# Self attention in float32r parts with heads in the array's halves, causal block zeroed by GpSimd; four slots of probabilities in cross attention

## The chip, the cores and the metric

The kernel runs on one core of a Trainium2 chip. The metric is the device time of one launch in microseconds (us), lower is better. A profile of one execution lies beside the timed runs. In names of engines, PE is TensorE (PEld its loads of weights), DVE VectorE, ACT ScalarE, POOL GpSimd, SP the engine that issues most DMAs.

## What is computed

```python
# B=8 batches, S=512 rows, D=256, 16 heads of 16; ctx has 1601 keys
def xattn(query, ctx, mask, W_q, b_q, W_k, b_k, W_v, b_v, W_o, b_o):
    q, k, v = heads(query @ W_q.T + b_q), heads(ctx @ W_k.T + b_k), heads(ctx @ W_v.T + b_v)
    scores = where(mask, einsum('bhqd,bhkd->bhqk', q, k) / sqrt(16), -1e9)
    return merge(softmax(scores) @ v) @ W_o.T + b_o

def ffn(x, ...):
    h = rms(x, n1_w)
    q, k, v = rms(heads(h @ wq.T), qn_w), rms(heads(h @ wk.T), kn_w), heads(h @ wv.T)
    scores = einsum('bhqd,bhkd->bhqk', q, k) / 4, and -inf above the diagonal (causal)
    ao = merge(softmax(scores) @ v) @ wo.T;  ao[:, :, :64] = 0
    x = x + ao
    # then four experts, weighted by the two best of a gate, also with columns 0:64 zeroed
    return x + moe(rms(x, n2_w))

x = x + xattn(layernorm(x), ctx, mask, ...)
x = x + ffn(layernorm(x), ...)
```

## The kernel before

Five stages run one after the other over all eight batches, with a barrier between: preparation (projections for cross attention), cross attention (`cross_phase`), the stage that makes self attention's queries, keys and values (`self_inputs_phase`, "inputs"), self attention (`self_phase`), and the experts. Within a stage each engine has a program written out by hand, and semaphores tie them. What is passed in PSUM goes through rings of banks of 128x512 float32: the writer's `acquire` waits until a bank was released, the reader's `take` until it is full, and each ring is used strictly in turn. So the order in which an engine's program lists its work is the order in which it is done.

**Both attentions** work on groups of four heads, four groups a batch, 32 in all. A head's keys and queries lie as "stacks": rows are parts of the numbers (a high part and what it leaves), so that products of parts add up to full precision, and columns are the 512 rows or the keys. For each step j, which is a tile of 128 keys, and each of the four heads, TensorE computes the scores transposed (keys by queries), ScalarE takes the exponential into `probs`, and TensorE multiplies these with the values (`products`), which accumulates over the steps in one bank, `pv`. The row maximum, needed in the exponent, comes from a second computation of the scores the other way round, a group or two ahead: TensorE makes a tile ("chunk"), VectorE takes its maximum (L1042 in cross, L1766 in self), and after a whole group negates them into `neg_nat`; transposes bring them as rows into the query stack (`shift_rows` and `rows_in` in cross, `max_rows` and `rows_in` / `row_in` in self). A row of ones beside them in the key stack makes the score matmul subtract the maximum. At the end of a group `pv` is copied to `o_t` (L998 by ScalarE in cross, L1821 by VectorE in self), transposed back (`natural`), divided and stored.

**Cross attention** has 13 steps a group. Its stacks are float32r with 50 rows per head, two heads in the two halves of the array's rows (0 to 63 and 64 to 127). A score (L855) stands beside a chunk of the other half (L840). ScalarE's exponential of step j (L1018) writes slot `step % 2` of `probs`, and before it comes `act.wait_ge(pv_done, step + 1)`; `pv_done` starts at 2 and grows by one with each step's products (L892).

**Inputs**: each batch is normalised, projected to queries and keys (ScalarE copies them to `qk`), squared and summed by head (L1473, L1477), raised to the power -1/2 by GpSimd (L1246), multiplied in by VectorE, and split in three bf16 parts, which stand in six blocks of 16 columns per head in `q_nat` and `k_nat`. The split alternates: ScalarE casts (L242), GpSimd (queries) or VectorE (keys) subtracts (L255), and ScalarE copies a part to its other blocks (L246). TensorE transposes them, two heads to a bank of bf16, ScalarE (L1364) copies six of eight banks and VectorE two to the stacks, which go to DRAM.

**Self attention** has four steps a group; step j needs only queries from 128 j on, and maxima of row tile tt only 128 (tt + 1) keys. A score is a matmul of 99 rows (L1710) followed by one of `causal_k` against an identity (L1713), which adds a large negative number above the diagonal in the first 128 columns. Maxima (L1637) add `causal_q` in VectorE's own instruction. Which maxima stand in which step is said by `self_side_work`. There are four score banks and three for maxima, two slots of `probs`, and two of VectorE's unused output `junk`. At the stage's start ScalarE casts the experts' weights to `w_hi` and GpSimd subtracts them into `w_lo` (L1624), eight pieces.

## Time and profile before

| | us |
|---|---|
| median of 3 timed runs | 3133.93 |
| lowest, highest | 3130.89, 3141.12 |
| the profiled execution's own time | 3131.76 |
| its span in the trace | 3130.1 |
| PE, DVE, ACT, POOL busy | 2748.4, 2043.3, 1756.9, 320.1 |

All rows read from the trace are of that one profiled execution. Busy time doesn't hold register and semaphore instructions. In the table of stages in the section of rows, the column PEclk is the clock that TensorE was granted, as a share of 2.4 GHz: 1.00 is 2.4 GHz and 0.50 is 1.2 GHz. The stages end, in us from the start of the span, at about 341, 1,602, 1,977, 2,422 and 3,130.

### The profile page before, as it was taken

The page shows a single profiled execution, that of the slowest core. Times are in us where ns is not written, and L with a number is a line of the kernel's source. Part 1 is how long each engine was busy: PE and PEld are TensorE (multiplying, and loading weights), DVE is VectorE, ACT ScalarE, POOL GpSimd, SP SyncE. Part 2 cuts the span into 40 slices and gives each one's busy share as a digit, 9 for nine tenths or more (in the row PEclk, how much of TensorE's full clock was granted, in tenths as well). Part 3 has the DMA queues.
Part 4 walks back from the last instruction along what each step waited for, and adds up shares of the span by engine and source line. Part 5 has one row for each costly group of instructions (what it writes and reads, how often), then busy time and mean ns, then how long its engine had stood idle before and what let it go on. Part 6 is the DMA issues. An engine that isn't in the chain of part 4 may idle for free. (4 is left out here: it accounts for less than half of the span.)

```text
span 3130.1 us, 50035 instructions
## 1 busy us (share of the span) xinstructions
PE 2748.4 (88%) x16582; PEld 1577.9 (50%) x16582; DVE 2043.3 (65%) x4877; ACT 1756.9 (56%) x3180; POOL 320.1 (10%) x144
## 2 busy tenths in 40 slices
PE   5888799999999999999976675588888899999999
PEld 4666433333333333333334554344443788887887
DVE  3454788888888888888417776578777433333332
ACT  3544177777777787777734667555565122222222
POOL 2111100000000000000006777200000000000000
PEclk9999699999999999999967887799999899999999
DMA  5878913333333333332016443433334000000000
GB/s 215 316 291 291 259 33 66 67 67 73 61 61 61 61 61 61 67 67 63 4 36 208 146 137 102 111 84 82 86 81 103 21 27 27 27 27 27 25 3 14
DMA packets 113718, 283.30 MB, mean 91 GB/s; under 512 B 43843, under 2 KB 70515, under 8 KB 109555
## 3 DMA queue, kind: packets, MB, share of 16 engines
q1 hardware_dynamic: 108531, 266.23, 31.4%
q0 software_dynamic: 5008, 14.96, 1.5%
q8 instruction: 78, 1.28, 0.2%
q14 instruction: 101, 0.83, 0.1%
HBM read 165.30 MB, written 113.34 MB: 89 GB/s over the span
## 5 line engine op out<-in xcount | busy, mean ns | idle before, releaser
L1042 DVE TENSOR_REDUCE cross_mx<-psum 128x1 f32<-128x512 f32 x1536 | 966.2, 684 | 118.0 <-PE psum L840 103.4
L1018 ACT ACTIVATE cross_probs<-psum 128x512 f32<-128x512 f32 (+1 forms) x1664 | 859.8, 602 | 258.0 <-PE psum L892 242.4
L855 PE MATMUL psum<-cross_q_stack,cross_k_stack 50*128 50x512 f32 (+1 forms) x1248 | 536.0, 480 | 19.1 <-ACT cross_probs L1018 9.5
L840 PE MATMUL psum<-cross_k_stack,cross_q_stack 50*128 50x512 f32 (+1 forms) x1536 | 541.6, 429 | 0.4 <-DVE cross_mx L1042 0.4
L855 PEld LDWEIGHTS psum<-cross_q_stack,cross_k_stack 50*128 50x128 f32 (+1 forms) x1248 | 208.2, 183 | 482.7 <-ACT cross_probs L1018 387.7
L2045 ACT ACTIVATE expert_h<-psum 128x512 f32<-128x512 f32 x192 | 114.9, 599 | 444.7 <-PE psum L1971 444.6
L892 PE MATMUL psum<-cross_probs,cross_v_aug 128*17 128x512 f32 (+1 forms) x2496 | 339.4, 617 | 0.0
L1766 DVE CUSTOM_DVE_ANT_0 self_junk<-psum,causal_q 128x128 bf16<-128x128 f32 (+3 forms) x534 | 244.3, 487 | 65.5 <-PE psum L1637 28.9
L1749 ACT ACTIVATE self_probs<-psum 128x256 f32<-128x256 f32 (+3 forms) x512 | 196.4, 440 | 121.2 <-PE psum L1713 118.9
L840 PEld LDWEIGHTS psum<-cross_k_stack,cross_q_stack 50*128 50x128 f32 x1536 | 244.0, 188 | 8.5 <-DVE cross_mx L1042 7.0
L840 PE MATMUL psum<-kept_k,kept_q 50*128 50x512 f32 (+1 forms) x512 | 186.5, 455 | 13.1 <-DVEq L1030 12.8
L1637 PE MATMUL psum<-self_k_stack,self_q_stack 96*128 96x128 bf16 (+3 forms) x534 | 164.5, 315 | 36.2 <-DMA self_vs<-scratch_vs 18.8
L1980 PE MATMUL psum<-kept_down_w,expert_h 128*128 128x192 f32 x1024 | 180.1, 335 | 6.4 <-DVE expert_acc L2155 6.2
L855 PE MATMUL psum<-kept_q,kept_k 50*128 50x512 f32 (+1 forms) x416 | 179.5, 476 | 5.8 <-ACT cross_probs L1018 2.8
L1980 PEld LDWEIGHTS psum<-kept_down_w,expert_h 128*128 128x128 f32 x1024 | 173.4, 196 | 10.3 <-DVE expert_acc L2155 8.8
L1246 POOL TENSOR_TENSOR inputs_head_rs<-inputs_head_ms,half 128x64 f32<-128x64 f32 x16 | 168.7, 10546 | 22.5 <-DVE inputs_head_ms L1477 22.5
L1710 PE MATMUL psum<-self_q_stack,self_k_stack 99*128 99x256 bf16 (+3 forms) x512 | 156.0, 310 | 7.4 <-issue 1.9
L855 PEld LDWEIGHTS psum<-kept_q,kept_k 50*128 50x128 f32 (+1 forms) x416 | 70.6, 184 | 156.2 <-ACT cross_probs L1018 126.8
L2155 DVE SCALAR_TENSOR_TENSOR expert_acc<-psum,expert_lg,expert_acc 128x192 f32<-128x192 f32 x128 | 51.9, 416 | 129.8 <-PE psum L1980 129.8
L1969 PE MATMUL psum<-expert_h_hi,kept_w_hi 128*128 128x512 f32 x320 | 128.8, 402 | 7.5 <-DVE expert_h_lo L2166 7.5
L1241 POOL MEMSET inputs_vs<- 128x1088 f32 x1 | 1.0, 1005 | 1263.7 <-POOLq L708 1263.7
L1970 PE MATMUL psum<-expert_h_lo,kept_w_hi 128*128 128x512 f32 x320 | 127.2, 398 | 0.0
(203 smaller groups left out, 4275.2 us busy)
## 6 DMA issues: line engine op xcount, KB each, us to landing
cross_k_stack<-scratch_k SPq DMA_DIRECT2D x144, 200.2 KB, 7.3
scratch_k<-prep_k_part SPq DMA_DIRECT2D x32, 801.0 KB, 8.7
scratch_q<-prep_q_stack SPq DMA_DIRECT2D x8, 2048.0 KB, 13.0
prep_mask_b<-mask POOLq DMA_DIRECT2D x9, 1601.0 KB, 7.1
scratch_v<-prep_v_aug SPq DMA_DIRECT2D x8, 1768.0 KB, 7.0
self_k_stack<-scratch_ks SPq DMA_DIRECT2D x36, 384.0 KB, 4.2
self_q_stack<-scratch_qs SPq DMA_DIRECT2D x36, 384.0 KB, 4.8
prep_ctx_sb<-ctx_t SPq DMA_DIRECT2D x8, 1601.0 KB, 16.1
```

What stands on the lines that cost most here:

```text
L840: last = mm(out, q_stack[g][half(e), r, t * P:(t + 1) * P], k_stack[g][half(e), r, lo:lo + w], start=not masked, stop=True, skip_group_che ...
L855: mm(bank[0:r, :], k_stack[g][half(hh), hh // 2, j * P:j * P + r], q_stack[g][half(hh), hh // 2, :], start=not masked, stop=True, skip_gro ...
L892: last = mm(pv[32 * hh:32 * hh + VW, :], v_aug[g][0:r, j, hh, :], probs[0:r, (g * NKT + j) % 2, hh, :], start=j == 0, stop=j == NKT - 1)
L1018: act.activation(probs[0:r, step % 2, hh, :], bank[0:r, :], ACT.Exp).then_inc(s_sems[1], 1)
L1042: dve.tensor_reduce(mx[:, tt * HG + 2 * pair + e, c:c + 1], bank[:, 0:WIDE], AX.X, ALU.max)\
L1246: pool.tensor_tensor(rs, ms, exponents, ALU.pow).then_inc(sem_out, 1)
L1637: mm(bank[:, 0:w], q_stack[0:PARTS, h, tt * P:(tt + 1) * P], k_stack[0:PARTS, h, 0:w], start=True, stop=True).then_inc(m_sems[0], 1)
L1710: mm(bank[:, 0:S - lo], k_stack[0:ROWS, h, lo:lo + P], q_stack[0:ROWS, h, lo:S], start=True, stop=False)
L1749: act.activation(probs[:, j % 2, hh, 0:S - P * j], bank[:, 0:S - P * j], ACT.Exp)\
L1766: dve.tensor_tensor_reduce(junk[:, (mr.n + mr.before) % 2, 0:w], bank[:, 0:w], causal_q[:, S - w:S], 1.0, -FLT_MAX, ALU.add, ALU.max, mx[: ...
L1969: mm(bank[:, :], high, hi[:, kt, :], start=kt == 0, stop=False)
L1980: last = mm(bank[:, 0:w], src[:, kt, tt * P:(tt + 1) * P], down_w[:, at + kt * w:at + (kt + 1) * w], start=kt == 0, stop=kt == kts - 1)
```

## The change

**Cross attention**: `probs` has four slots instead of two. The wait counts that hang on it change with it; the order of the instructions stays.

```diff
-    PV_STEPS = NG * NKT
+    PV_STEPS, SLOTS = NG * NKT, 4
...
-        probs = sb("probs", [P, 2, HG, S])
+        probs = sb("probs", [P, SLOTS, HG, S])
...
-            act.sem_inc(pv_done, 2)
+            act.sem_inc(pv_done, SLOTS)
...
-                        act.activation(probs[0:r, step % 2, hh, :], bank[0:r, :], ACT.Exp).then_inc(s_sems[1], 1)
+                        act.activation(probs[0:r, step % SLOTS, hh, :], bank[0:r, :], ACT.Exp).then_inc(s_sems[1], 1)
```

**Inputs**: `q_nat` and `k_nat` become float32r with 64 columns per head, of which 50 are used: a high part twice, its rest once, and ones. ScalarE casts once and copies once, VectorE subtracts once for keys and GpSimd once for queries. A bank holds two heads, transposed in float32 and copied as 128x512. GpSimd clears both arrays once at the start. The scratch arrays in DRAM grow from 1.57 to 2.1 MB for keys and for queries and batch.

```diff
-        q_nat, k_nat = sb("q_nat", [P, TT, H, PARTS], BF16), sb("k_nat", [P, TT, H, PARTS], BF16)
+        q_nat, k_nat = sb("q_nat", [P, TT, H, RH], F32R), sb("k_nat", [P, TT, H, RH], F32R)
...
-                for part in range(3):
-                    cast_part(act, k_part, keys[u], K_BLOCKS, part, k_split, b)
+                act.activation(part(k_nat, HI_AT), keys[u], ACT.Copy).then_inc(k_hi_ready, 1)
+                act.wait_ge(k_hi_ready, b + 1)
+                act.activation(part(k_nat, LO_AT), part(k_nat, HI_AT).bitcast(F32), ACT.Copy).then_inc(k_copied, 1)
...
-                        bank = sr.take().bitcast(BF16)
-                        act.activation(dst[:, 2 * pair:2 * pair + 2, :],
-                                       bank[0:PARTS, :].rearrange("p (h n) -> p h n", h=2), ACT.Copy)\
-                            .then_inc(s_sems[1], 1)
+                        bank = sr.take()
+                        act.activation(dst[:, pair, :], bank[:, 0:S], ACT.Copy).then_inc(s_sems[1], 1)
```

On ScalarE, near the end of the stage, the queries of the last batch (`inputs_q_nat`) and the copies of stacks stand like this before:

```order
L242 ACTIVATE inputs_q_nat<-inputs_qk 128x64x16 [waits inputs_queries_ready]
L246 ACTIVATE inputs_q_nat<-inputs_q_nat 128x64x16 [waits inputs_q_cast]
L246 ACTIVATE inputs_q_nat<-inputs_q_nat 128x64x16
L242 ACTIVATE inputs_q_nat<-inputs_qk 128x64x16 [waits inputs_q_left]
L246 ACTIVATE inputs_q_nat<-inputs_q_nat 128x64x16 [waits inputs_q_cast]
L242 ACTIVATE inputs_q_nat<-inputs_qk 128x64x16 [waits inputs_q_left]
L1364 ACTIVATE inputs_k_stack<-psum 96x1024 [waits inputs_s_full,inputs_k_stored]
```

On ScalarE in the same place of the changed kernel:

```order
L1339 ACTIVATE inputs_k_nat<-inputs_qk 128x64x16 [waits inputs_keys_ready]
L1341 ACTIVATE inputs_k_nat<-inputs_k_nat 128x64x16 [waits inputs_k_hi_ready]
L1345 ACTIVATE inputs_q_nat<-inputs_qk 128x64x16 [waits inputs_queries_ready]
L1347 ACTIVATE inputs_q_nat<-inputs_q_nat 128x64x16 [waits inputs_q_hi_ready]
L1325 ACTIVATE inputs_k_stack<-psum 128x512 [waits inputs_s_full,inputs_k_stored]
```

The two waits for `inputs_q_left` (GpSimd's subtractions) are gone from ScalarE's queue, and four of six passes over the queries; the copies follow at once.

**Self attention** is written in the manner of cross attention: stacks of float32r with 50 rows, two heads in the array's halves, a score beside a chunk of the other half, three score banks and four for maxima, four slots of `probs` and four of `junk`. The exponentials of step j + 1 start after those of one head of step j. Row tiles of maxima come widest first, so that a wide score stands beside a chunk of another width (`self_tile(j)` is 3 - j). The matmul of `causal_k` is gone; GpSimd zeroes the part above the diagonal in `probs` instead, once per step, and the products wait for it. Behind each of these selects stands one of 128 pieces of the subtraction of `w_lo`. The output copy to `o_t` moves from VectorE to ScalarE, VectorE's row copy goes to ScalarE too, rows are two instead of three, and the last batch has a variant without maxima of a batch that doesn't exist.

```diff
-            mm(bank[:, 0:S - lo], k_stack[0:ROWS, h, lo:lo + P], q_stack[0:ROWS, h, lo:S],
-               start=True, stop=False)
-            mm(bank[:, 0:P], ident_b, causal_k, start=False, stop=True).then_inc(s_sems[0], 1)
...
+            def score(sr, g, hh, j):
+                lo, bank = P * j, sr.acquire()
+                mm(bank[:, 0:S - lo], k_stack[half(hh), 2 * g + hh // 2, lo:lo + P],
+                   q_stack[half(hh), 2 * g + hh // 2, lo:S], start=True, stop=True).then_inc(s_sems[0], 1)
...
+            for n in range(B * PV_STEPS):
+                group, j = n // TT, n % TT
+                fourth = (0, HG, 2 * HG, 3 * HG + (2 if group < B * NG - 1 else 0))[j]
+                pool.wait_ge(s_sems[1], S_FIRST + group * G_S + fourth + 1 + N_S)
+                pool.affine_select(out=probs[:, j, :, 0:P], in_=probs[:, j, :, 0:P], compare_op=ALU.is_ge, fill=0.0,
+                                   base=0, pattern=[[0, HG], [1, P]], channel_multiplier=-1).then_inc(selected, 1)
+                span = slice(n * piece, (n + 1) * piece)
+                pool.tensor_tensor(w_lo[:, span], w_lo[:, span].bitcast(F32), w_hi[:, span].bitcast(F32), ALU.subtract)\
+                    .then_inc(w_split, 1)
...
+            def products(b, g, j):
+                pe.wait_ge(selected, b * PV_STEPS + (g * TT + j + 1))
```

On TensorE, in a group's step 2, from its last score to the transposes of the new maxima (`psum<-self_k_stack,self_q_stack` is a chunk, `psum<-self_q_stack,self_k_stack` a score, `psum<-self_probs,self_vs` the products of the step before; `s_free` and `m_free` are the releases of score and maxima banks), before:

```order
L1637 MATMUL psum<-self_k_stack,self_q_stack 128x128 [waits self_m_free]
L106 REGISTER_ALU
L1710 MATMUL psum<-self_q_stack,self_k_stack 128x256 [waits self_s_free]
L1713 MATMUL psum<-causal_k,identb 128x128
L1679 MATMUL psum<-self_probs,self_vs 17x384 [waits self_s_free]
L1679 MATMUL psum<-self_probs,self_vs 17x384 x3
L1643 REGISTER_ALU
L106 REGISTER_ALU [waits self_neg_ready]
L1648 MATMUL psum<-identb,self_neg_nat 3x128 [waits self_m_free]
L1648 MATMUL psum<-identb,self_neg_nat 3x128 x3
```

On TensorE, the products of the same step and what stands around them after the change:

```order
L1626 MATMUL psum<-self_q_stack,self_k_stack 128x128 [waits self_s_free]
L100 REGISTER_ALU
L1621 MATMUL psum<-self_k_stack,self_q_stack 128x256 [waits self_m_free]
L1653 REGISTER_ALU
L1658 MATMUL psum<-self_probs,self_vs 17x384 [waits self_selected]
L1658 MATMUL psum<-self_probs,self_vs 17x384 x3
L1631 REGISTER_ALU
L100 REGISTER_ALU [waits self_neg_ready]
L1635 MATMUL psum<-identf,self_neg_nat 128x128 [waits self_s_free]
L1635 MATMUL psum<-identf,self_neg_nat 128x128 x3
```

The products waited for the release of score banks, that is for ScalarE, and now wait for GpSimd's `selected`; they stand behind one pair of the next step instead of behind all four of its scores. The rows' transposes follow in both.

On GpSimd, from the start of self attention, before:

```order
L1624 TENSOR_TENSOR kept_w_lo<-kept_w_lo,kept_w_hi 128x1024 [waits self_w_cast] x4
L1624 TENSOR_TENSOR kept_w_lo<-kept_w_lo,kept_w_hi 128x2048 [waits self_w_cast]
L1624 TENSOR_TENSOR kept_w_lo<-kept_w_lo,kept_w_hi 128x512 [waits self_w_cast]
L1624 TENSOR_TENSOR kept_w_lo<-kept_w_lo,kept_w_hi 128x2048 [waits self_w_cast]
L1624 TENSOR_TENSOR kept_w_lo<-kept_w_lo,kept_w_hi 128x1024 [waits self_w_cast]
```

On GpSimd, the same place after:

```order
L1598 MEMSET self_neg_nat 128x1024
L1606 AFFINE_SELECT self_probs<-self_probs 128x4x128 [waits self_s_free,self_w_cast]
L1609 TENSOR_TENSOR kept_w_lo<-kept_w_lo,kept_w_hi 128x76
L1606 AFFINE_SELECT self_probs<-self_probs 128x4x128 [waits self_s_free]
L1609 TENSOR_TENSOR kept_w_lo<-kept_w_lo,kept_w_hi 128x76
```

The long subtractions are gone from the stage's start, and select and short piece alternate through all 128 steps.

## Rows read from the trace of the kernel before

**Rows 1.** Windows by stage: start:end, length, busy us (count) per engine, PEclk, DMA share, GB/s

```profile
core 0: us, PE busy (x) PEld busy (x) DVE busy (x) ACT busy (x) POOL busy (x), PEclk, DMA share, GB/s
...
341.00:1602.00 1261.00, 1222.32 (x7428) 451.81 (x7428) 1043.18 (x1826) 951.44 (x1825) 0.00 (x0) 0.95 0.33 63
1604.00:1977.00 373.00, 233.26 (x1536) 179.34 (x1536) 235.96 (x528) 220.26 (x256) 228.21 (x49) 0.78 0.42 140
1977.00:2422.00 445.00, 369.99 (x3242) 180.90 (x3242) 343.57 (x1399) 256.71 (x619) 21.76 (x8) 0.95 0.34 88
```

**Rows 2.** Windows, a steady stretch of cross attention, 700 to 1000 us

```profile
700.00:1000.00 300.00, 291.42 (x1871) 107.41 (x1872) 263.24 (x460) 239.07 (x460) 0.00 (x0) 1.00 0.35 64
```

**Rows 3.** Waits in cross attention: engine, tile, line <- what ended them: us, times, longest

```profile
ACT cross_probs L1018 <- PE psum L892: 242.4, 321, 2.9
```

**Rows 4.** Timeline in cross attention: start us, us, engine, line, instruction, [idle before <- releaser]

```profile
903.28 0.42 PEld L866 LDWEIGHTS psum<-identf,cross_neg_nat 128*128 128x128 f32 x4 [0.55 <-issue]
...
908.44 0.49 PE L855 MATMUL psum<-cross_q_stack,cross_k_stack 50*128 50x512 f32 x1
...
908.78 0.39 PE L855 MATMUL psum<-cross_q_stack,cross_k_stack 50*128 50x512 f32 x1
...
909.01 2.72 DVE L1042 TENSOR_REDUCE cross_mx<-psum 128x1 f32<-128x512 f32 x4 [0.34 <-PE psum L840]
...
910.18 1.20 ACT L991 ACTIVATE cross_q_stack<-psum 2x512 fp32r<-2x512 f32 x2
...
917.07 6.21 DVE L1042 TENSOR_REDUCE cross_mx<-psum 128x1 f32<-128x512 f32 x10 [0.71 <-PE psum L840]
...
923.05 2.07 ACT L1018 ACTIVATE cross_probs<-psum 128x512 f32<-128x512 f32 x4 [0.62 <-PE psum L892]
```

**Rows 5.** Tile cross_o_t, its copies: count: least/mean/most ns, first to last start

```profile
L998 ACT ACTIVATE cross_o_t<-psum x32: 591/598/601, 391.1 to 1549.0; 128x512 f32<-128x512 f32 x32
```

**Rows 6.** Tile inputs_head_ms, its last step in each of eight batches

```profile
L1477 DVE TENSOR_SCALAR inputs_head_ms<-inputs_head_ms x8: 226/226/229, 1644.9 to 1926.9; 128x128 f32<-128x128 f32 x8
```

**Rows 7.** Tile self_o_t, its copies in the 32 groups

```profile
L1821 DVE COPY self_o_t<-psum x32: 691/692/692, 2019.2 to 2419.2; 128x512 f32<-128x512 f32 x32
```

**Rows 8.** Windows, a steady stretch of self attention, 2110 to 2210 us

```profile
2110.00:2210.00 100.00, 86.05 (x779) 42.64 (x776) 79.66 (x332) 60.16 (x148) 0.00 (x0) 1.00 0.34 85
```

**Rows 9.** Timeline in self attention

```profile
2196.44 0.43 DVE L1785 COPY self_q_stack<-psum 3x512 bf16<-3x512 bf16 x1
2196.50 1.55 ACT L1732 ACTIVATE self_q_stack<-psum 3x512 bf16<-3x512 bf16 x3 [1.48 <-PE psum L1648]
...
2204.02 1.05 PE L1679 MATMUL psum<-self_probs,self_vs 128*17 128x512 f32 x8
...
2205.00 0.39 PE L1637 MATMUL psum<-self_k_stack,self_q_stack 96*128 96x512 bf16 x1
...
2206.94 0.18 DVE L1776 CAST self_neg_nat<-self_neg 128x16 bf16<-128x16 f32 x1
```

**Rows 10.** Windows, the last group of cross attention, 1580 to 1600 us

```profile
1580.00:1600.00 20.00, 18.95 (x64) 3.89 (x63) 0.00 (x0) 9.63 (x18) 0.00 (x0) 0.50 0.00 1
```

**Rows 11.** Timeline in the inputs stage: squares in two batches, then the last batch's queries

```profile
1640.09 2.49 DVE L1473 TENSOR_TENSOR inputs_squares<-inputs_qk 128x512 f32<-128x512 f32 x4
...
1803.91 5.87 DVE L1473 TENSOR_TENSOR inputs_squares<-inputs_qk 128x512 f32<-128x512 f32 x4
...
1951.21 1.06 ACT L242 ACTIVATE inputs_q_nat<-inputs_qk 128x1024 bf16<-128x1024 f32 x1 [3.91 <-DVE inputs_qk L1488]
...
1964.38 5.61 ACT L1364 ACTIVATE inputs_q_stack<-psum 96x1024 bf16<-96x1024 bf16 x6
```

**Rows 12.** Timeline, a select in preparation, then the start of self attention

```profile
1.57 0.29 POOL L211 TENSOR_SCALAR_AFFINE_SELECT identf<-identf 128x128 f32<-128x128 f32 x1 [0.50 <-POOL identf L210]
...
1978.99 4.69 POOL L1624 TENSOR_TENSOR kept_w_lo<-kept_w_lo,kept_w_hi 128x1024 fp32r<-128x1024 f32 x2 [21.04 <-ACT kept_w_hi L1737]
...
1994.07 4.42 DVE L1776 CAST self_neg_nat<-self_neg 128x16 bf16<-128x16 f32 x1
```

**Rows 13.** Timeline in cross attention while the granted clock was 0.50

```profile
397.97 1.91 PE L892 MATMUL psum<-cross_probs,kept_v 128*17 128x512 f32 x8
```

446 lines of the change are left out of this document (237 added, 209 removed).

## The prediction

> **What bounds the kernel now.** I read the stage table first [rows 1]: cross attention takes 1,261 us, the stage that prepares self attention's queries and keys (called inputs here) 373, self attention 445. The rest, 1,050 us of preparation before and experts behind, runs the same code after the change: a third of the time can't move.
>
> In cross attention no engine is full: in a steady stretch VectorE is busy 263.24 of 300 us (88%), ScalarE 239.07 (80%) [rows 2]. The waits say why: ScalarE's exponentials waited 242.4 us for the products of L892 [rows 3], the largest wait of either engine in this stage. In the timeline this is one short idle time per step: 0.62 us idle, then four exponentials in 2.07 us; a step is 2.69 us [rows 4]. With two slots of probabilities, the exponentials of step j+1 overwrite those of step j-1, and must wait until its products are done. A group of 13 steps lasts (1549.0 - 391.1) / 31 = 37.35 us by the 32 copies of the output [rows 5]. Its share of the busy times is 32.8 us of VectorE and 29.8 of ScalarE.
>
> In the inputs stage a ring of dependencies returns every (1926.9 - 1644.9) / 7 = 40.3 us [rows 6]: mean squares, GpSimd's power, normalising, projections, squares again. In self attention a group of four heads takes (2419.2 - 2019.2) / 31 = 12.90 us [rows 7]. Of that, from a steady 100 us, VectorE is busy 80%, 10.3 us, and ScalarE 60%, 7.8 us [rows 8]. Nobody is full: short waits hand on from engine to engine.
>
> **Cross attention, four slots.** No instruction is added or moved; only the wait for products is loosened by two steps. TensorE's order stays, and behind it scores wait for three banks and maxima for four. The 0.62 us goes; next is VectorE, whose floor leaves at most 37.35 - 32.8 = 4.55 us a group. Can TensorE feed it? A pair (one score and one maximum tile, in the two halves of the array) follows the one before after 908.78 - 908.44 = 0.34 us, and the products take 0.98, by self attention's of the same form (2205.00 - 2204.02, [rows 9]). So TensorE needs 52 x 0.34 + 13 x 0.98 + 12 transposes at 0.105 = 31.7 us a group, 1.1 below VectorE: it fits, with little room. I followed a step: VectorE takes a tile each 0.62 us (ten in 6.21, [rows 4]), and has up to four banks, 1.86 us beyond the one it reads. The pair behind the products comes 0.7 us late, which 1.86 less a latency of 909.01 - 908.44 = 0.57 and a release of 0.15 covers. It isn't covered after the two pairs of row copies on ScalarE (1.20 us each, [rows 4]), when banks come free late, nor where the output copy waits for the last products; I put 1.3 us a group for these three places. So 34.1 us a group, 3.25 saved, x 31 = 101 us. The last group has no maxima and runs on TensorE at a granted 0.50, its level of 1.2 GHz [rows 10]; there TensorE itself is 95% busy, and little is won: 2 us. Together -103. Bounds: 0 (another wait takes the whole place) to -141 (VectorE's floor); I take the value by the floor, since the wait that goes is the only one ScalarE shows in size.
>
> **The inputs stage.** Six blocks of bf16 columns per head (three parts) become three of float32r (two parts). ScalarE loses, for keys and for queries, three casts and three copies for one cast and one copy, and waits for two subtractions fewer; the 12 copies of stacks per batch shrink from 96x1024, six in 5.61 us, to 128x512, which by the exponentials' rate ((2.07 - 0.6) / 3 = 0.49 each) are six in 3.1 [rows 4, 11]: 5 us a batch. TensorE's 128 bf16 transposes become 64 of float32, 0.105 each (four in 0.42, [rows 4]), which is 6.7 us for some 7 now: nothing. But the ring isn't ScalarE's. What counts is what lies on it. VectorE's squares took 5.87 us for four where GpSimd subtracted beside them, and 2.49 where it was idle [rows 11]. One subtraction of two goes, and the other ends before most of the squares: -3.1 of these 3.4. The values come earlier by 0.6, because ScalarE empties the projection's banks sooner. So -3.7 x 7 = -26 us. At the stage's end, ScalarE works on the last batch's queries from 1951.21 to 1964.38 + 5.61 = 1969.99 [rows 11]: 7.6 of splitting, twelve copies of stacks. After, it is two passes at 1.06 for the split and 3.1 twice: 8.3 with handovers of 0.5, -10, given back 1 for a store of 2.1 MB instead of 1.6. Two memsets of 128x4096 come onto GpSimd at the start, beside the first projection, where GpSimd has nothing else to do; up to 2 us, of which I put 1. Sum -34, bounds -10 and -45.
>
> **Self attention.** Per group, in turn:
>
> TensorE: the 16 causal matmuls go (16 x 0.053 at 2.4 GHz) and the 16 row transposes become 8. Scores and maxima, each K=96 to 99 one after another, become 16 pairs in the halves. A pair's 0.34 for 512 columns, scaled to its wider tile (512, 384, 256, 512), gives 4 x (0.34 + 0.26 + 0.20 + 0.34) = 4.6 us; the products 2.7 as now (the widest 0.98), falling with their columns; 12 transposes 1.3. Together 8.6.
> ScalarE: 7.8 now, less three copies of rows in 1.55 [rows 9], plus four at 0.60, plus the output copy 0.60: 9.2.
> VectorE: 10.3 now, less the output copy 0.69 [rows 7], the row copy 0.43, two casts and a subtraction at 0.18 [rows 9] and their handovers, 0.65: 8.5. It no longer waits for its own junk slot.
> GpSimd: per step a select of 128x512 and a subtraction of 76 columns. A select of 128x128 took 0.29, two subtractions of 1024 columns 4.69 [rows 12]; so 0.5 to 1.2 us (a fixed part, or none), and 0.2 to 0.4. It is hidden where four exponentials lie between: the products of step j wait until one pair of the step after is out.
> ScalarE is thus the fullest. I followed a group with these numbers. ScalarE stands idle 0.9 + 0.3 us before the first row copy (the products of step 1 and the transposes are ahead of it), 0.25 before the new group's first exponential (rows must be in place), 0.35 behind the products of step 2, and 0.7 behind those of step 0 in step 2; 2.5 in all, but 0.4 of it is in the busy share already: 11.3 us. Saved 1.6 x 31 = 50 us.
> Ends: at the start VectorE's first small cast took 4.42 us, and what followed was late too, while GpSimd subtracted w_lo [rows 12]; that work is now cut in 128 pieces behind the selects, -6 (4.2 by that cast, 2 put for what followed it), given back 1 for bigger first loads. At the end 22 tiles of maxima for a batch that doesn't exist go, -3, an estimate, since most of them lie beside other work. Self attention: -58. Bounds: +37 (rival four) to -120 (9.2 us, ScalarE alone).
>
> GpSimd can hold VectorE off: a cast of 128x16 took 4.42 us beside its subtraction [rows 12] and 0.18 elsewhere [rows 9]. If each of the three small operations of a group's negation met a select, that would be 2 us a group at most, and VectorE's slack of 11.3 - 8.5 = 2.8 takes it; I put nothing more. The Trainium skill, GPSIMD Engine Reference, Key points, says that the two engines share their SBUF interface, with contention when VectorE is in a two-port mode or has two SBUF inputs.
>
> A pair in the halves costs 0.34 us where its rows stand [rows 4], though 512 columns at 2.4 GHz are 0.21: the halves overlap, but not fully. The Trainium skill, TensorEngine Tiling (Array Packing), Key Properties, says that separate tiles run loads and matmuls in parallel; by full parallelism a pair would cost 0.21 and TensorE 6.9 us a group. ScalarE's sum would stay.
>
> **The sum** is made against the profiled execution's own 3,131.8 us (span 3,130.1), 2 below the median of 3,133.9: 3,131.8 - 103 - 34 - 58 = 2,937. I say 2,940.
>
> **The rivals**, from 2,940.
> One, cross attention keeps part of the wait: TensorE in order becomes what it waits for (31.7 us of work in 34.1 is 93%). For: the small room. Price: half of what was won, 35.6 a group instead of 34.1, +47: 2,987.
> Two, self attention wins nothing in its groups, because the chain score, exponential, select, products is longer by GpSimd and every bank of a narrow tile is used up at once. Against: GpSimd's 0.5 to 1.2 us lies beside 0.8 to 2 us of exponentials. +50: 2,990.
> Three, better: the handovers cost half of what I put, 33.3 and 10.4 us a group: 31 x (0.8 + 0.9) = -53: 2,887.
> Four, TensorE falls to 1.2 GHz through self attention. It stood at 0.50 in the last cross group though it was 95% busy [rows 10]. At that clock eight products take 1.91 us [rows 13], and a pair at least 512 columns at 1.2 GHz, 0.43. So 16 pairs in 4.6 x 0.43 / 0.34 = 5.8, products 2.7 x 1.91 / 0.98 = 5.3, transposes 2.5, 13.6 us and 0.5 of handovers, 14.1 a group: +87: 3,027. Against: cross attention, which has the same pairs and products, was granted 1.00 in its steady stretch [rows 2].
> Five, slower: the same in cross attention. Four pairs and the products then need 4 x 0.43 + 1.91 = 3.63 us a step, 49.7 us a group with 2.5 of transposes, instead of 34.1. Each such group costs 15.6 us, and from 13 of the 31 on everything won (195 us) is gone; all of them and rival four give 3,510. Against: there TensorE gets busier, not idler. The Trainium skill, TensorE: Matmul & The Clock Gate, says that the clock is halved unless the engine's activity releases it; by that alone a busier cross attention keeps 2.4 GHz.
>
> **Chances.** Forecast 0.50 (own range 2,900 to 2,975), one 0.16, two 0.14, three 0.12, four 0.05, five 0.03. The range from 2,860 to 3,005 takes in the forecast and rivals one to three (0.92, and some 0.85 with the tails of each); four and five lie outside. A measurement here can tell 0.3%, 9 us. Faster by more: all but rival five and a bit, 0.96; within: 0.01; slower: 0.03.
>
> **What would show it.** Right: ScalarE's wait for the cross products falls from 242 to under 60 us, and VectorE's busy share in a steady stretch rises from 88 to 95% or more; output copies come each 34 us; the inputs' mean squares each 36.5; self attention's output copies, now on ScalarE, each 11.3, with ScalarE near 80% busy. Wrong: a clock under 0.95 in either attention; selects over 1.5 us; the score load waiting for maxima's banks most of the time; or row copies slower than 0.6.

## The result and the profile after

The changed kernel takes 3,107.89 us (median of 6 runs, 3,103.06 to 3,118.87) against 3,134.11 before: a ratio of 0.9924, 95% interval 0.9901 to 0.9948. That is 26 us faster, where 194 were forecast, and outside the forecast range of 2,860 to 3,005. Its profiled execution has a span of 3,105.4 us, 24.7 less than the 3,130.1 before.

The windows of the changed kernel by stage (columns as in [rows 1]; the last row is the experts):

```profile
core 0: us, PE busy (x) PEld busy (x) DVE busy (x) ACT busy (x) POOL busy (x), PEclk, DMA share, GB/s
341.00:1557.00 1216.00, 1150.16 (x7428) 438.70 (x7428) 1037.58 (x1826) 952.23 (x1825) 1.81 (x3) 0.97 0.34 66
1557.00:1896.00 339.00, 212.38 (x1024) 162.48 (x1024) 205.10 (x520) 120.53 (x192) 217.21 (x44) 0.80 0.47 179
1896.00:2404.00 508.00, 454.87 (x2444) 224.38 (x2444) 278.38 (x1190) 297.84 (x681) 122.28 (x257) 0.63 0.25 87
2404.00:3105.40 701.40, 661.40 (x3224) 569.24 (x3224) 259.76 (x735) 174.02 (x263) 9.11 (x8) 0.97 0.07 22
```

By the first instruction of each stage, the stages moved like this: preparation +1.8 us, cross attention -48.7 (forecast -103), inputs -33.7 (forecast -34), self attention **+55.9** (forecast -58), experts 0. Self attention is where the gain went, and the granted clock stands beside it: 0.63 over the stage, where [rows 1] has 0.95.

The tiles that mark each group or batch (compare [rows 5], [rows 6] and [rows 7]):

```profile
L957 ACT ACTIVATE cross_o_t<-psum x32: 593/597/598, 392.9 to 1515.3; 128x512 f32<-128x512 f32 x32
...
L1438 DVE TENSOR_SCALAR inputs_head_ms<-inputs_head_ms x8: 226/226/227, 1597.5 to 1855.6; 128x128 f32<-128x128 f32 x8
...
L1747 ACT ACTIVATE self_o_t<-psum x32: 597/597/605, 1921.2 to 2386.8; 128x512 f32<-128x512 f32 x32
```

A cross group takes 1,122.4 / 31 = 36.2 us (37.35 before, 34.1 forecast). The ring of the inputs stage returns every 36.9 us (40.3; 36.5). A self group takes 15.02 us (12.90; 11.3).

The windows of single groups of self attention, from output copy to output copy, first of the kernel before:

```profile
2109.04:2124.06 15.02, 11.37 (x101) 5.55 (x102) 10.04 (x43) 7.67 (x19) 0.00 (x0) 1.00 0.28 72
2124.06:2136.20 12.14, 10.93 (x101) 5.44 (x100) 10.16 (x43) 7.68 (x19) 0.00 (x0) 1.00 0.35 87
2136.20:2148.34 12.14, 10.94 (x101) 5.44 (x100) 10.17 (x43) 7.67 (x19) 0.00 (x0) 1.00 0.33 88
```

and of the changed kernel:

```profile
2117.81:2134.29 16.48, 15.77 (x78) 7.64 (x78) 8.62 (x38) 9.05 (x21) 3.78 (x9) 0.50 0.24 80
2134.29:2148.17 13.88, 12.29 (x78) 6.25 (x78) 8.69 (x38) 9.05 (x21) 3.79 (x9) 0.75 0.29 95
...
2178.54:2192.47 13.93, 12.34 (x78) 6.29 (x78) 8.59 (x38) 9.05 (x21) 3.79 (x9) 0.75 0.28 95
```

Two things are to be seen. Before, a group takes 12.14 us in its rhythm, and every fourth, where a batch turns, 14.6 to 17.0; the 12.90 of the prediction was the mean of both. After, the same work takes 13.9 us in a group that was granted 0.75 and 16.5 in one at 0.50. A straight line through these two against 1/clock (3.9 us for each unit) gives 12.6 at 1.00; that is an estimate, no group of this kernel was granted 1.00. The work of two engines came out as forecast: VectorE 8.6 us a group (8.5), ScalarE 9.05 (9.2). TensorE's did not: it is busy 12.3 to 15.8 us a group, where 8.6 were forecast, and so it is the fullest engine, not ScalarE.

ScalarE's exponentials in the changed cross attention with TensorE's products between them, in the timeline (compare [rows 4]), and the waits over the stage:

```profile
904.98 2.06 ACT L977 ACTIVATE cross_probs<-psum 128x512 f32<-128x512 f32 x4 [0.53 <-PE psum L814]
...
906.07 1.05 PE L851 MATMUL psum<-cross_probs,cross_v_aug 128*17 128x512 f32 x8
907.05 0.50 PE L814 MATMUL psum<-cross_q_stack,cross_k_stack 50*128 50x512 f32 x1
...
907.58 2.14 ACT L977 ACTIVATE cross_probs<-psum 128x512 f32<-128x512 f32 x4 [0.54 <-PE psum L814]
```

```profile
ACT cross_probs L977 <- PE psum L814: 204.0, 324, 12.6
DVE cross_mx L1001 <- PE psum L799: 73.2, 123, 4.9
```

The idle 0.62 us per step became 0.54, with another releaser: not the products, but the next score (L814). The wait for products is gone as forecast; a wait for the score took its place, 204.0 us where 242.4 were. VectorE's busy share in the steady stretch is 90% (269.33 of 300 us), not 95.

### The profile page after: what moved, and what is told of

It is laid out like the page before. It is cut to its first block and busy times, and to the rows that moved or that the text cites. A ratio compares the mean times of both kernels' runs of the same rounds, so it can differ in the third digit from the quotient of the medians.

```text
span 3105.4 us, 46898 instructions
## 1 busy us (share of the span) xinstructions
PE 2742.2 (88%) x15264; PEld 1592.6 (51%) x15264; DVE 1940.0 (62%) x4658; ACT 1698.9 (55%) x3178; POOL 406.6 (13%) x388
## 5 line engine op out<-in xcount | busy, mean ns | idle before, releaser
L977 ACT ACTIVATE cross_probs<-psum 128x512 f32<-128x512 f32 (+1 forms) x1664 | 860.6, 605 | 205.8 <-PE psum L814 204.0
L814 PE MATMUL psum<-cross_q_stack,cross_k_stack 50*128 50x512 f32 (+1 forms) x1248 | 492.6, 458 | 43.2 <-ACT cross_probs L977 38.6
L799 PE MATMUL psum<-cross_k_stack,cross_q_stack 50*128 50x512 f32 (+1 forms) x1536 | 502.1, 417 | 0.4 <-DVE cross_mx L1001 0.4
L814 PEld LDWEIGHTS psum<-cross_q_stack,cross_k_stack 50*128 50x128 f32 (+1 forms) x1248 | 204.8, 180 | 459.1 <-ACT cross_probs L977 395.6
L1796 DVE CUSTOM_DVE_ANT_0 self_junk<-psum,causal_q 128x512 bf16<-128x512 f32 (+3 forms) x512 | 237.2, 489 | 200.5 <-PE psum L1621 197.2
L851 PE MATMUL psum<-cross_probs,cross_v_aug 128*17 128x512 f32 (+1 forms) x2496 | 329.7, 600 | 0.4 <-ACT cross_probs L977 0.4
L1626 PE MATMUL psum<-self_q_stack,self_k_stack 50*128 50x256 f32 (+3 forms) x512 | 215.6, 511 | 38.6 <-ACT self_q_stack L1735 32.9
L1621 PE MATMUL psum<-self_k_stack,self_q_stack 50*128 50x512 f32 (+3 forms) x512 | 220.0, 526 | 15.1 <-DMA self_vs<-scratch_vs 14.1
L1626 PEld LDWEIGHTS psum<-self_q_stack,self_k_stack 50*128 50x128 f32 x512 | 120.2, 267 | 182.5 <-issue 76.7
L799 PE MATMUL psum<-kept_k,kept_q 50*128 50x512 f32 (+1 forms) x512 | 175.1, 445 | 11.9 <-DVEq L989 11.6
L814 PE MATMUL psum<-kept_q,kept_k 50*128 50x512 f32 (+1 forms) x416 | 167.4, 463 | 12.7 <-ACT cross_probs L977 11.4
L814 PEld LDWEIGHTS psum<-kept_q,kept_k 50*128 50x128 f32 (+1 forms) x416 | 70.3, 183 | 150.5 <-ACT cross_probs L977 127.5
L1658 PE MATMUL psum<-self_probs,self_vs 128*17 128x512 f32 (+3 forms) x1024 | 144.8, 653 | 0.2 <-POOL self_probs L1606 0.2
```

The costliest lines, as they stand in the source:

```text
L799: last = mm(out, q_stack[g][half(e), r, t * P:(t + 1) * P], k_stack[g][half(e), r, lo:lo + w], start=not masked, stop=True, skip_group_che ...
L814: mm(bank[0:r, :], k_stack[g][half(hh), hh // 2, j * P:j * P + r], q_stack[g][half(hh), hh // 2, :], start=not masked, stop=True, skip_gro ...
L851: last = mm(pv[32 * hh:32 * hh + VW, :], v_aug[g][0:r, j, hh, :], probs[0:r, (g * NKT + j) % SLOTS, hh, :], start=j == 0, stop=j == NKT - 1)
L977: act.activation(probs[0:r, step % SLOTS, hh, :], bank[0:r, :], ACT.Exp).then_inc(s_sems[1], 1)
L1621: mm(bank[:, 0:w], q_stack[half(e), 2 * g + pair, tt * P:(tt + 1) * P], k_stack[half(e), 2 * g + pair, 0:w], start=True, stop=True).then_i ...
L1626: mm(bank[:, 0:S - lo], k_stack[half(hh), 2 * g + hh // 2, lo:lo + P], q_stack[half(hh), 2 * g + hh // 2, lo:S], start=True, stop=True).th ...
```

## The experiments

Each run is compared with the kernel before on the same chip (medians 3,133 to 3,136 us). The code cuts show the lines that matter; "..." stands for lines left out. Times without an interval are of one run.

**Cross attention alone.** The four slots put into the kernel before, nothing else:

```diff
-        probs = sb("probs", [P, 2, HG, S])
+        probs = sb("probs", [P, SLOTS, HG, S])
...
-            act.sem_inc(pv_done, 2)
+            act.sem_inc(pv_done, SLOTS)
...
```

> The kernel before with only the four slots of probabilities in cross attention; inputs and self attention as they were. Read from the trace of the changed kernel, a group of cross attention went from 37.35 to 36.2 us and the last group got shorter: 36 + 13 = 49 us in the stage. If that comes from the slots alone, this kernel takes 3134 - 45 = 3085 to 3095 us, its self attention stays at 445 us with a granted clock of 0.95, and ScalarE still waits some 0.54 us per step, now for the score behind the products. The rival says that cross attention was helped by something else, such as the smaller programs around it: then less than 20 us are saved.

3,097.29 us, ratio 0.9902 (0.9871 to 0.9933): 35 us faster. A cross group takes (1,512.9 - 389.3) / 31 = 36.25 us, as in the changed kernel, so the slots alone do that; self attention keeps its 12.14 us rhythm at 1.00. The time is 2 us above the expected range. The changed kernel's inputs and self attention together thus cost 11 us by the medians, though inputs alone bring 34.

**More work for TensorE.** A matmul on all 128 rows in front of each maxima tile in self attention, 128 columns and 384:

```diff
...
                 bank = mr.acquire()
+                mm(bank[:, 0:128], ident_b, causal_q[:, 0:128], start=True, stop=True)
                 mm(bank[:, 0:w], q_stack[half(e), 2 * g + pair, tt * P:(tt + 1) * P],
```

> The changed kernel with one more matmul ahead of each maxima tile of self attention, 128 rows by 128 columns of bfloat16 into the same bank, which the tile then overwrites: the result is the same, the work of TensorE is larger by 16 matmuls a group. Theory A: self attention (15.0 us a group, granted clock 0.64) is slow because the clock falls, and it falls because TensorE does too little there; then the added work raises the clock towards 1.00, a group falls towards 12 us, and the kernel takes 3000 to 3060 us. Theory B: the group is slow by its chain of waits (score, exponential, select by GpSimd, products), and the clock follows the idle time; then the added work costs 16 x 0.05 to 0.1 us a group, 3110 to 3150 us.

> As the run with 128 columns of added work, but 384 columns: 16 x 0.16 us a group at 2.4 GHz, 16 x 0.32 at 1.2 GHz. Theory A: the clock is at 1.00 for nearly all of self attention, a group takes 11.5 to 13.5 us, 3000 to 3060 us. Theory B: a group takes 17 to 20 us, 3180 to 3270 us.

3,480.49 us, ratio 1.1113 (1.1071 to 1.1156), and 3,566.73 us. Both theories missed, and by far. The windows of the one with 128 columns:

```profile
2000.00:2100.00 100.00, 100.00 (x345) 47.88 (x345) 34.81 (x140) 35.62 (x78) 14.26 (x30) 0.50 0.15 52
2200.00:2300.00 100.00, 100.00 (x345) 47.73 (x343) 34.07 (x138) 38.06 (x81) 14.26 (x30) 0.50 0.15 51
```

TensorE is busy 100% by the profile and yet stays at 0.50, so this busy time alone did not bring the clock back. And 512 small matmuls cost 373 us, 0.73 each, where 0.05 to 0.1 was expected; the 0.73 holds the lost overlap and the lower clock too. The timeline shows what their place does: score, filler and maxima tile now start one behind the other.

```profile
2202.32 0.47 PE L1627 MATMUL psum<-self_q_stack,self_k_stack 50*128 50x128 f32 x1
2202.73 0.29 PE L1621 MATMUL psum<-causal_q,identb 128*128 128x128 bf16 x1
2202.95 0.58 PE L1622 MATMUL psum<-self_k_stack,self_q_stack 50*128 50x256 f32 x1
```

The filler takes the whole array between two tiles that had used its two halves at once, and the next starts 0.41 us behind the score and 0.22 behind the filler. The Trainium skill, TensorEngine Tiling (Array Packing), Key Properties, says that changing the tiling mode drains TensorE; these starts agree with it, though they don't tell a drain from other causes of a delay. From here on the theory was that the clock follows how full the array's rows are over time (theory C in the expectations).

**GpSimd's select.** Left out:

```diff
-                pool.affine_select(out=probs[:, j, :, 0:P], in_=probs[:, j, :, 0:P], compare_op=ALU.is_ge, fill=0.0,
-                                   base=0, pattern=[[0, HG], [1, P]], channel_multiplier=-1).then_inc(selected, 1)
...
```

> The changed kernel without GpSimd's select in self attention (nothing zeroes the part above the diagonal); the products wait for the fourth exponential instead. GpSimd keeps its short subtractions at their places. Theory A: the clock stays near 0.64 and a group at 14.5 to 15.0 us, 3090 to 3108 us. Theory B: the select's 0.63 us and its handover leave the chain four times a group, 13 us or less a group, 3040 us or less.

3,121.47 us (the part above the diagonal is not zeroed in this run), no gain and above both expected ranges: a group takes (2,404.1 - 1,938.8) / 31 = 15.01 us with the select gone and 15.02 with it. A select takes 0.63 us and is hidden. And the old way of masking, put back between the halves in place of the select:

```diff
-                   q_stack[half(hh), 2 * g + hh // 2, lo:S], start=True, stop=True).then_inc(s_sems[0], 1)
+                   q_stack[half(hh), 2 * g + hh // 2, lo:S], start=True, stop=False)
+                mm(bank[:, 0:P], ident_b, causal_k, start=False, stop=True).then_inc(s_sems[0], 1)
...
```

> The changed kernel with the causal block made again as before: a matmul of the causal constant against an identity on all 128 rows behind each score, and no select by GpSimd; the products wait for the fourth exponential. Theory C with what the fillers showed (a matmul on all rows between the two halves ends their overlap): 16 such matmuls a group cost some 0.3 to 0.7 us each, 20 to 26 us a group, 3260 to 3460 us. Rival: as a share of the work on all rows they raise the clock, and the group gets faster than 15.0 us, under 3108 us.

3,469.02 us, a group (2,745.6 - 1,920.3) / 31 = 26.6 us, clock 0.50 throughout. So GpSimd's select isn't a side dish of this change: with the old matmul in place, heads in the halves lose 334 us against the kernel before (one run, 9 us above the expected range).

**Equal widths.** Each maxima tile stands beside a score of its own width:

```diff
 def self_tile(j):
-    return TT - 1 - j
+    return (TT - 2 - j) % TT
...
```

> The changed kernel with another order of the maxima's row tiles in self attention, so that each score stands beside a tile of its own width (384, 256, 128, 512 columns instead of 384 beside 512, 256 beside 384, 128 beside 256, 512 beside 128). The work is the same. Theory C, formed after filler matmuls between the halves held the clock at 0.50 with TensorE 100% busy: the clock falls where TensorE's time goes to matmuls on one half of the array's rows alone. Equal widths leave less of such time: clock 0.8 or more, 12.0 to 13.5 us a group, 3010 to 3060 us. Rival D: the clock has nothing to do with how the halves are filled: 0.60 to 0.68, 14.3 to 15.0 us a group, 3085 to 3110 us.

3,074.45 us, ratio 0.9808 (0.9784 to 0.9831), 33 us faster than the changed kernel, with the same instructions in another order. 13.74 us a group, each at a clock of 0.75: between the two theories' bounds. The windows show where in a group the clock moves:

```profile
2104.00:2109.00 5.00, 3.64 (x28) 2.10 (x26) 1.66 (x9) 3.92 (x9) 0.94 (x2) 1.00 0.07 26
2109.00:2115.00 6.00, 5.78 (x34) 2.51 (x32) 5.02 (x19) 3.88 (x10) 1.90 (x4) 0.51 0.48 158
2115.00:2118.00 3.00, 3.00 (x24) 1.69 (x22) 2.01 (x10) 1.29 (x5) 0.95 (x2) 0.85 0.21 79
```

From 2,104 to 2,109 TensorE has narrow tiles and waits for the row copies (busy 3.64 of 5); behind that the clock is 0.51. From 2,109 to 2,115 it has the wide tiles and products; behind that it rises again. So each group is slow in its widest part. That the narrow, partly idle stretch ahead (the lull) is what lets the clock fall was a reading of these windows; the next four runs test it.

**Fillers that part no halves.** In front of the products of each step of the changed kernel, and, in the kernel with equal widths, two a group in the lull, before the wait for the row copies (the second is shown):

```diff
                         if j == TT - 1 and not last:
+                            pe.wait_ge(mr.free, mr.base + (mr.n + 1))
+                            for _ in range(2):
+                                mm(mr.banks[mr.n % len(mr.banks)][:, 0:S], ident_b, causal_q[:, 0:S], start=True, stop=True)
                             rows_in_place(sr, rows_at, b * NG + g + 1)
...
```

> The changed kernel with one added matmul a step in self attention, on all 128 rows, 512 columns of bfloat16, in front of the products, where TensorE often waits for GpSimd's select (into the bank of the next maxima tile, which overwrites it). It breaks no pair of halves. Theory C: more of the time goes to all rows, the clock rises: 0.75 or more, 12.5 to 14 us a group, 3020 to 3075 us. Rival D: the clock stays at 0.60 to 0.68 and a group takes 0.2 to 1.7 us more, 3110 to 3165 us.

> The kernel with equal widths (3074 us, 13.64 us a group, granted clock 0.75) with two added matmuls a group, on all 128 rows, 512 columns of bfloat16, at the one place where TensorE stands idle: ahead of its wait for the row copies. In that kernel's trace each group's clock falls some 4 us behind a stretch of narrow tiles and idle time (0.45 and 0.91 us) around the row copies. Theory C: that lull lets the clock fall; filled, the clock is 0.85 or more, and a group takes 12.4 to 13.2 us (12.6 is what the groups' times give for 1.00): 3035 to 3060 us. Rival D: the clock's fall has another cause; clock 0.70 to 0.78 and 13.6 to 14.3 us a group: 3074 to 3095 us.

3,150.31 us with the first, within rival D's range: 16.0 us a group, the clock up to 0.70 from 0.64, not to 0.75, and its price higher than its gain. 3,071.72 us, ratio 0.9793 (0.9763 to 0.9823), with the second: a group takes 13.61 us instead of 13.74, in a clock of 0.79 from 2,050 to 2,300 us. Both raise the clock a little; the first costs 42 us and the second wins no more than can be measured. The lull's filler came out almost on rival D's bounds (13.6 us, 0.78), short of those of theory C, so filling the lull isn't enough. But its groups differ, and two of them stood at 1.00:

```profile
1972.27:1984.46 12.19, 10.52 (x82) 5.31 (x79) 8.51 (x38) 8.82 (x23) 3.83 (x9) 1.00 0.35 112
1984.46:1996.56 12.10, 10.19 (x80) 5.17 (x79) 8.43 (x38) 8.74 (x22) 3.78 (x9) 1.00 0.29 107
```

That is the best measure of this self attention at full clock with all row copies on ScalarE: 12.1 to 12.2 us, less than the 12.6 of the straight line.

**The lull made shorter.** In the kernel with equal widths, VectorE takes one of the two row copies of each pair:

```diff
-                for e in range(2):
-                    at = slice(e * RH + SHIFT, e * RH + SHIFT + 2)
-                    act.activation(q_stack[at, 2 * g + pair, :], bank[at, 0:S], ACT.Copy)\
+                at = slice(RH + SHIFT, RH + SHIFT + 2)
+                act.activation(q_stack[at, 2 * g + pair, :], bank[at, 0:S], ACT.Copy).then_inc(s_sems[1], 1)
...
+            def row_in(b, at, turn, g, pair):
+                dve.wait_ge(s_sems[0], at)
+                rows = slice(SHIFT, SHIFT + 2)
+                dve.tensor_copy(q_stack[rows, 2 * g + pair, :], s_banks[turn % N_S][rows, 0:S]).then_inc(rows_ready, 1)
...
```

> The kernel with equal widths, but VectorE, which is idle for a third of self attention, takes one of the two row copies of each pair, so that ScalarE and VectorE copy at the same time. No filler. ScalarE's chain at the row copies shortens by 2 x 0.60 us. Theory C (the lull around the row copies lets the clock fall): the lull is shorter, so the clock rises by more than 0.03 besides what the shorter chain itself saves; 12.0 to 12.8 us a group, 3020 to 3050 us. Rival D: only the chain gains, 12.7 to 13.3 us at the clock of 0.75, 3045 to 3065 us.

> Both of these together. Theory C: clock 0.9 or more, 11.6 to 12.4 us a group, 3005 to 3035 us. Rival D: no faster than the kernel with the rows on VectorE alone.

3,048.42 us, ratio 0.9714 (0.9666 to 0.9762), and with the lull's fillers 3,037.66 (one run). Both theories had a range that holds 3,048, so the first doesn't decide between them, and the second lies within what single executions of the first took (3,028.78 to 3,058.65). A group of the first takes 12.80 us on average, but most groups take either more or less:

```profile
2060.54:2074.06 13.52, 12.65 (x80) 6.40 (x77) 9.96 (x40) 7.63 (x20) 3.82 (x9) 0.75 0.32 100
2074.06:2087.53 13.47, 12.36 (x78) 6.37 (x77) 9.89 (x40) 7.57 (x21) 3.78 (x9) 0.75 0.26 96
2087.53:2098.88 11.35, 9.79 (x80) 5.23 (x77) 9.73 (x40) 7.59 (x20) 3.80 (x9) 1.00 0.34 116
2098.88:2112.54 13.66, 12.65 (x80) 6.31 (x77) 9.90 (x40) 7.59 (x20) 3.80 (x9) 0.75 0.29 97
```

One program, mainly two rhythms: 11.35 us at 1.00 and 13.6 at 0.75, with the same instructions.

**Rows alone.** In the runs so far timing or work changed with the clock. Here only the rows change, each half using 64 rows instead of 50; the added ones hold zeros and no instruction is added:

```diff
         def half(hh):
-            return slice((hh % 2) * RH, (hh % 2) * RH + RK)
+            return slice((hh % 2) * RH, (hh % 2) * RH + RH)
```

> The changed kernel, with each matmul of scores and maxima in self attention over 64 rows of its half instead of 50; the 14 added rows hold zeros, and no instruction is added. Theory C: the granted clock goes by how much of the array's rows TensorE has in use over the time; 128 instead of 100 rows in a pair raise it from 0.64 to 0.70 or more, a group from 15.0 to 13.5 to 14.5 us, 3055 to 3090 us. Rival E: only filled time counts, not rows: 0.62 to 0.66, 14.8 to 15.2 us, 3100 to 3113 us.

> The kernel with equal widths and rows by both engines (3048 us; 12.8 us a group, which was 11.3 at a clock of 1.00 and 13.6 at 0.75), with 64 rows a half as above. Theory C: more groups run at 1.00, a group takes 11.3 to 12.3 us, 3000 to 3035 us. Rival E: no change, 12.5 to 13.1 us, 3038 to 3058 us.

> Equal widths, rows by both engines, the two fillers of a group and 64 rows a half. Theory C: nearly all groups at 1.00, 11.2 to 11.8 us, 2990 to 3015 us. Rival E: as the kernel with the fillers and 50 rows, 12.2 to 12.7 us, 3025 to 3045 us.

In the changed kernel: 3,073.58 us, ratio 0.9809 (0.9755 to 0.9864), 34 us faster by zeros alone, 13.7 us a group at 0.75 instead of 15.0 at 0.64. The same 250 us of the changed kernel and of this one:

```profile
2050.00:2300.00 250.00, 229.95 (x1254) 113.45 (x1252) 141.85 (x609) 149.84 (x349) 62.54 (x132) 0.63 0.25 85
...
2050.00:2300.00 250.00, 223.33 (x1392) 110.87 (x1390) 156.91 (x675) 165.77 (x386) 68.65 (x145) 0.75 0.28 96
```

In the kernel with equal widths and both engines' row copies: **3,000.23 us**, ratio 0.9578 (0.9549 to 0.9607), every inner group at the full clock:

```profile
2105.55:2116.86 11.31, 9.77 (x78) 5.19 (x77) 9.70 (x40) 7.56 (x20) 3.76 (x9) 1.00 0.33 115
2116.86:2128.19 11.33, 9.79 (x80) 5.24 (x77) 9.73 (x40) 7.58 (x20) 3.79 (x9) 1.00 0.35 116
2128.19:2139.52 11.33, 9.76 (x80) 5.21 (x77) 9.73 (x40) 7.58 (x20) 3.80 (x9) 1.00 0.35 117
```

With the fillers added to it: 3,001.66 us. Once the clock holds, a filler brings nothing. Theory C's ranges held in all three; rival E (filled time alone) fell. What exactly the chip measures isn't settled by this, only that the same instructions over more rows were granted more of the clock. Other parts of the change, such as bf16 becoming float32r and fewer columns being streamed in a group, weren't tested by themselves.

**Cross attention's new wait.** Three runs. The products of a step in two blocks:

```diff
-                            products(b, g, sr, j - 1, scored[j - 1])
+                            products(b, g, sr, j - 1, scored[j - 1], (0, 1))
                         next_scores(sr, mr, *after, (1, 2), units, at, masked)
+                        if j > 0:
+                            products(b, g, sr, j - 1, scored[j - 1], (2, 3))
...
```

> The changed kernel with cross attention's products of a step in two halves: two heads behind the first pair of the next step, two behind the third. Theory S: with four slots ScalarE runs out of scores, because the products hold TensorE for 0.98 us and the next score then takes 0.53 us more, while two banks ahead hold only 0.98 us of exponentials; two blocks of 0.49 us are covered. ScalarE's wait for scores falls from 175 us to under 70, a group from 36.2 to 35.0 to 35.4 us, 3068 to 3085 us. Rival: TensorE is full, since a pair before a product doesn't overlap it; the wait changes its place, a group stays at 36.0 to 36.6 us, 3100 to 3120 us.

3,378.54 us, ratio 1.0793 (1.0768 to 1.0819): neither theory. The timeline tells why:

```profile
907.59 1.04 PE L851 MATMUL psum<-cross_probs,cross_v_aug 128*17 128x512 f32 x4
908.56 0.50 PE L814 MATMUL psum<-cross_q_stack,cross_k_stack 50*128 50x512 f32 x1
```

Two heads' products hold TensorE for 908.56 - 907.59 = 0.97 us, as long as all four heads' did (907.05 - 906.07 = 0.98 in the changed kernel). So the four heads, whose products write to four column tiles, overlap in a way that two blocks of two lose, and a step pays 0.97 twice. With four pairs of 0.34 that makes 3.3 us of TensorE a step, 43 for 13 steps, and a group took (1,780.3 - 387.8) / 31 = 44.9 us. The score banks:

```diff
-        s_banks = [psum[:, i * 512:(i + 1) * 512] for i in range(4, 7)]
+        s_banks = [psum[:, i * 512:(i + 1) * 512] for i in range(4, 6)]
...
-            act.sem_inc(s_sems[1], 3)
+            act.sem_inc(s_sems[1], 2)
```

> The changed kernel with two score banks instead of three in cross attention. Theory B3: with four slots ScalarE runs out of scores because three banks hold two exponentials ahead (0.98 us) while the products (0.98) and the next score (0.53) go by, 0.54 us idle a step. With two banks the idle time is at least 0.49 us a step longer: a group 42 to 48 us instead of 36.2, the kernel 3290 to 3480 us. Rival: the idle time comes from VectorE's banks or from TensorE being full: less than 2 us a group, under 3170 us.

3,575.66 us; a group takes (1,955.1 - 390.6) / 31 = 50.5 us. The direction is that of theory B3, the size is above its 42 to 48 us, and the clock was lower too, 0.81 over the groups. The groups at 0.92 took 45.9 us, within its range; that the lower clock makes the rest is argued from this. So the new wait hangs on the score banks. And the halves, each maxima tile beside a score in the same half:

```diff
-                    chunk(mr, at + hh // 2, units, 1 - hh % 2, masked)
+                    chunk(mr, at + hh // 2, units, hh % 2, masked)
...
```

> The changed kernel with each maxima tile of cross attention in the same half of the array as the score beside it, so that no two overlap; all else is the same work. TensorE then needs some 0.4 to 0.5 us for each of the two: 50 to 60 us a group. Theory C: half of the rows idle for most of the time, and the granted clock of cross attention falls from 1.00 to 0.50 to 0.7, over 65 us a group, the kernel over 4000 us. Rival D: the clock stays at 0.95 or more, 45 to 60 us a group, 3400 to 3850 us.

3,306.44 us, 42.3 us a group, less than either theory put, as single tiles of 512 columns follow each other in 907.56 - 907.33 = 0.23 us, not 0.4:

```profile
907.33 0.39 PE L814 MATMUL psum<-kept_q,kept_k 50*128 50x512 f32 x1
907.56 0.39 PE L799 MATMUL psum<-cross_k_stack,cross_q_stack 50*128 50x512 f32 x1
```

The windows from 700 to 1,000 us, of this kernel:

```profile
700.00:1000.00 300.00, 298.97 (x1646) 128.06 (x1643) 231.89 (x405) 212.51 (x406) 0.00 (x0) 0.89 0.31 59
```

and of the changed one:

```profile
700.00:1000.00 300.00, 286.39 (x1924) 107.83 (x1916) 269.33 (x474) 246.59 (x474) 0.00 (x0) 1.00 0.35 63
```

The busier TensorE (99.7% to 95%) has the lower clock, with one half of its rows at a time. But 0.89 is far from the 0.50 to 0.7 of theory C, and outside rival D's 0.95 too: rows in use are a part of what the clock follows, not the whole.

## Why the prediction was wrong, step by step

**Inputs: right.** -33.7 us for -34. The squares of the last batches take 2.66 us instead of 5.87, as forecast from [rows 11], and the ring lost 3.4 us of 3.7:

```profile
1850.61 2.66 DVE L1434 TENSOR_TENSOR inputs_squares<-inputs_qk 128x512 f32<-128x512 f32 x4
```

**Cross attention: the step that failed is "next is VectorE".** The wait for products went, but next came the score, which stands behind the products on TensorE. I had checked the banks of maxima against the block of products, and not the banks of scores. Three score banks hold two exponentials ahead, 2 x 0.49 = 0.98 us; the products take 0.98 and the score behind them starts the exponential 0.53 later (907.05 to 907.58). That is the 0.54 us of idle time, and a step is 2.06 + 0.54 = 2.60 us where 2.69 stood. It is rival one in its size (it put 35.6 us a group; 36.2 came) and in part in its mechanism: TensorE in order is what ScalarE waits for, and more work there (the split products) or fewer banks both made it worse. Of the missing 54 us, 31 x 2.1 = 65 are here, and 11 came back behind the last of the 32 output copies: from there to the stage's end it took 42.5 us at a granted clock of 0.86, before 55.6 at 0.53. Those are luck of the profiled execution and not the change: with the four slots alone the same stretch took 55.6 us again, at 0.54, and the stage was 34 us shorter, not 49.

**Self attention: the steps that failed are "ScalarE is thus the fullest" and TensorE's 8.6 us, which took 1.00 for the clock.** VectorE's and ScalarE's terms were right. TensorE was busy 12.3 to 15.8 us a group, at a granted 0.75 to 0.50, and a group took 15.0 us for 11.3. The two groups at full clock (12.1 to 12.2 us) split the miss, as an estimate, since they have equal widths and two fillers: 0.85 us x 31 = 26 for handovers longer than I followed, and 2.87 x 31 = 89 for the clock. From a forecast of -58 that makes +57, and +55.9 was measured. That the clock, and not the chain of waits, is the large part is shown by the run with 64 rows: the same instructions, a higher clock, 1.3 us less a group.

This was rival four, to which I gave 0.05, and "a clock under 0.95 in either attention" was my own sign of being wrong. Its chance was too small, and its price only looks right: 14.1 us was for a group at 0.50 throughout, and such a group took 16.5; the mean of 15.0 comes from groups at 0.50 to 0.75. I held against it that cross attention has the same pairs and is granted 1.00 [rows 2]. The pairs aren't the same: in cross attention both tiles are 512 wide, while here the two of a pair differ in width, up to 512 beside 128, and over much of such a pair one half is empty. A sign was in my rows: the last group of cross attention, scores on one half alone, stood at 0.50 while 95% busy [rows 10]. The Trainium skill, TensorE: Matmul & The Clock Gate, says that the clock is throttled by default and that activity releases it; here a TensorE that was busy 100% by the profile stayed at 0.50, so the profile's busy share can't be taken for that activity.

**GpSimd: right.** The select takes 0.63 us (0.5 to 1.2 forecast) and costs nothing; the rival that GpSimd lengthens the chain (rival two) fell with the run without it.

With equal widths, row copies by both engines and 64 rows, the stage takes 388.0 us, 60 less than the 448.3 before. That this is near the -58 of the forecast is chance, as it needs three edits that the change doesn't have.

## What to carry to other kernels

When a kernel moves TensorE from matmuls on all rows to tiles in the array's halves, read the granted clock of every stretch and ask how many rows are in use over time, not only how busy the engine is: pair tiles of equal width, and let zero rows fill the halves where they are free. Whether filling a lull helps, measure; here it won nothing that could be told from noise. When a buffer is doubled, walk through all rings that feed the waiting engine and count in us what each holds against the longest block in front of it. And never put a matmul on the whole array between two tiles that are meant to overlap.

## What the hardware showed that I had not expected

- Zeros in 14 more rows of each half made the same program 34 us faster (3,107.89 to 3,073.58), and 48 in the better version (3,048.42 to 3,000.23), by the granted clock alone.
- A matmul of 128x128 on the whole array between two half tiles cost 0.73 us, not 0.05 to 0.1, with the lost overlap and the clock of 0.50 in it.
- Products with 17 columns for four heads, each in a column tile of its own, take 0.98 us, and for two heads 0.97.
- Two halves overlap only in part: a pair of 512 columns comes every 0.34 us [rows 4], two tiles in one half every 2 x 0.23 = 0.46.
- The same program in the same run can hold either clock from group to group: 13.6 us at 0.75 or 11.35 at 1.00. And the end of cross attention, the same code, ran at 0.86 in one execution and at 0.54 in another.
